# Soft-MoE dispatch with its four phases in another order, and the second batch's transposes and splits at later steps

### What is the reference?

```python
def ffn(x, norm_g, norm_b, slot_g, slot_b, scale, slot_embeds, Wg, bg, Wu, bu, Wd, bd):
    x = _layernorm(x, norm_g, norm_b)                       # 2 x 2048 x 128
    se = _layernorm(slot_embeds, slot_g, slot_b) * scale    # 16 experts x 64 slots x 128
    logits = jnp.einsum('bnd,esd->bnes', x, se)
    dispatch = jax.nn.softmax(logits, axis=1)               # over the 2048 tokens
    combine = jax.nn.softmax(logits.reshape(B, N, -1), axis=-1)
    slots = jnp.einsum('bnd,bnes->besd', x, dispatch)
    gate = gelu(einsum('besd,edf->besf', slots, Wg) + bg)
    up = einsum('besd,edf->besf', slots, Wu) + bu
    eout = einsum('besf,efo->beso', gate * up, Wd) + bd
    return jnp.einsum('bns,bso->bno', combine, eout)
```

### Which lines change?

Phases go through both slot halves of batch 0 and then both of batch 1, where they went through both batches of one half and then of the other. The four groups of batch 1 are transposed at steps 3, 6, 9 and 12 in place of 0, 2, 5 and 8. Their splits on GpSimd move from ahead of steps 2, 5, 8 and 11 to ahead of steps 17, 20, 24 and 28. The logits of steps 0 to 3 wait for group n's low part in place of all four. The wait of the first experts for their slots asks for three finished phases, not two.

```diff
-        PHASES = [(b, h) for h in range(2) for b in range(BATCH)]
+        PHASES = [(b, h) for b in range(BATCH) for h in range(2)]
...
         def group_step(c4):
-            return max(0, 3 * c4 - 1)
+            return 3 * (c4 + 1)
...
                 if n < BANKS:
-                    pe.wait_ge(tokens.xT_ready, tokens.HALF)
+                    pe.wait_ge(tokens.xT_ready, n + 1)
                 else:
                     wait_bank_read(pe, n - BANKS)
                 if t == 0:
                     pe.wait_ge(row_ready, p + 1)
                     pe.wait_ge(tokens.xT_ready, (b + 1) * tokens.HALF)
...
             def slots_ready(pe, j):
                 if j % CHUNKS == 0:
-                    pe.wait_ge(slots_low, 2 if j < CHUNKS else NP)
+                    pe.wait_ge(slots_low, NP - 1 if j < CHUNKS else NP)
...
-            early = {2: 4, 5: 5, 8: 6, 11: 7}
+            early = {TILES + 1: 4, TILES + 4: 5, TILES + 8: 6, TILES + 12: 7}
```

### Where does the old version spend its time?

How to read it: one execution, slowest core, us unless ns; L and a number is a source line. 1 busy time by engine, 2 the same in 40 slices (tenths; PEclk the granted TensorE clock), 3 DMA queues, 4 the chain that set the end, 5 groups by cost and what they waited for, 6 DMA issues and landing times. The chain is left out here.

```text
span 915.4 us, 17996 instructions
## 1 busy us (share of the span) xinstructions
PE 829.0 (91%) x5819; PEld 536.5 (59%) x5819; DVE 649.9 (71%) x1573; ACT 601.1 (66%) x1324; POOL 445.0 (49%) x371
## 2 busy tenths in 40 slices
PE   2759999998789999989999799999789999989998
PEld 2538777776534444666667466665334444766665
DVE  5746777776476666478786499999766575578774
ACT  2756766666337667788888454543347667888887
POOL 2127888888583222332222398989573222322222
PEclk9869999999699999999999799999899999999999
DMA  5010111111000000000000000000000000000001
GB/s 152 1 34 18 37 50 37 34 34 35 1 1 1 1 1 1 2 1 2 2 1 1 1 1 0 0 0 0 1 1 1 1 1 1 2 1 25 24 19 30
DMA packets 18557, 12.74 MB, mean 14 GB/s; under 512 B 3204, under 2 KB 17976, under 8 KB 18488
## 3 DMA queue, kind: packets, MB, share of 16 engines
q1 hardware_dynamic: 15784, 9.23, 3.5%
q0 software_dynamic: 544, 2.10, 0.7%
q10 hardware_dynamic: 2160, 0.53, 0.3%
HBM read 9.76 MB, written 2.10 MB: 13 GB/s over the span
## 5 line engine op out<-in xcount | busy, mean ns | idle before, releaser
L820 POOL TENSOR_TENSOR moe_el<-moe_e,moe_eh 128x512 f16<-128x512 f32 x42 | 48.6, 1158 | 158.4 <-ACT moe_e L804 158.4
L1230 POOL TENSOR_TENSOR moe_el<-moe_e,moe_eh 128x512 f16<-128x512 f32 x42 | 48.6, 1156 | 154.4 <-ACT moe_e L1175 154.4
L1084 DVE TENSOR_REDUCE moe_mx<-moe_M 128x1 f32<-128x512 f32 x128 | 82.9, 685 | 35.2 <-PE moe_M L948 35.2
L801 ACT ACTIVATE moe_eh<-moe_L,sc 128x512 f16<-128x512 f32 x128 | 87.9, 687 | 26.8 <-PE moe_L L681 25.7
L1172 ACT ACTIVATE moe_eh<-moe_L 128x512 f16<-128x512 f32 x128 | 76.3, 596 | 33.6 <-PE moe_L L938 33.6
L748 DVE TENSOR_REDUCE moe_comb_mx<-moe_M 128x1 f32<-128x512 f32 x112 | 75.6, 684 | 13.9 <-PE moe_M L656 13.9
L1944 PE MATMUL att_CUM<-att_kv,upto 128*128 128x360 f32 (+1 forms) x192 | 79.4, 509 | 0.9 <-POOL att_kv L2026 0.3
L1102 DVE TENSOR_TENSOR moe_el<-moe_L,moe_eh 128x512 f16<-128x512 f32 x86 | 58.2, 683 | 30.8 <-ACT moe_L L1178 30.8
L2026 POOL TENSOR_TENSOR att_kv<-att_qk,att_vx 128x1152 f32<-128x1152 f32 x32 | 69.6, 2174 | 20.8 <-DVE att_qk L2053 18.3
L736 DVE TENSOR_TENSOR moe_el<-moe_L,moe_eh 128x512 f16<-128x512 f32 x86 | 59.1, 688 | 28.5 <-ACT moe_L L808 28.3
L808 ACT ACTIVATE moe_L<-moe_L,sc 128x512 f32<-128x512 f32 x86 | 56.9, 662 | 2.8
(11 more groups left out here) (349 smaller groups left out, 2570.2 us busy)
## 6 DMA issues: line engine op xcount, KB each, us to landing
x_res<-in_x_dram POOLq DMA_DIRECT2D x2, 1024.0 KB, 11.2
ssm_ew<-in_Wg SPq DMA_DIRECT2D x16, 128.0 KB, 2.1
ssm_ew<-in_Wu SPq DMA_DIRECT2D x16, 128.0 KB, 2.2
ssm_ew<-in_Wd SPq DMA_DIRECT2D x16, 128.0 KB, 2.2
out<-x_res SPq DMA_DIRECT2D x16, 128.0 KB, 1.8
se_nat<-in_slot_embeds ACTq DMA_DIRECT2D x1, 512.0 KB, 4.9
wp_nat<-in_in_proj_w SPq DMA_DIRECT2D x1, 384.0 KB
wout_nat<-in_out_proj_w SPq DMA_DIRECT2D x1, 128.0 KB
```

The costliest lines, as they stand in the source:

```text
L801: nc.scalar.activation(self.eh[:, r, :], bank[:, :], ACT.Exp, bias=c.sc[:, k:k + 1]).then_inc(self.exp_hi, 1)
L1084: last = nc.vector.tensor_reduce(mx[:, j, c4:c4 + 1], MB[i % 2][:, :], AX.X, ALU.max).then_inc(maxed, 1)
```

### How long did it take before?

| what | value |
|---|---|
| median of three executions | 913.96 us |
| the profiled execution: its time, its span | 917.07 us, 915.4 us |
| TensorE, VectorE, ScalarE, GpSimd busy, share of the span | 91%, 71%, 66%, 49% |
| TensorE busy in 286 to 310 us (second phase of the first MoE) | 23.75 of 24.00 us |
| ScalarE, VectorE, GpSimd busy in the same 24 us | 17.16, 15.13, 6.03 us |
| granted TensorE clock in it | 1.00 |
| first logits of dispatch, first and second MoE | 260.8 us, 669.1 us |
| turning the maxima into a row (L975), eight matmuls | 1.03 us |
| one group's split on GpSimd (L399 and L400) | 0.61 + 1.16 us |

### What was expected?

TensorE was taken to bound dispatch. Its phase 0 waits were to go from 2.9 to 5.9 us, 3.0 more in each MoE, 6 in all, with 5.2 taken for overlap: 919.2 us, range 915 to 922.5 us.

### What happened to the run time?

The kernel needs nearly the same time, 0.36% more.

The changed kernel takes 917.18 us (median; 915.32 to 921.25), the kernel before 913.89 us (912.58 to 917.26). The ratio is 1.0036, 95% interval 1.0026 to 1.0046: slower by 3.3 us, 2.4 to 4.2.

What follows compares the result with a forecast made beforehand.

Steps and rivals of the forecast that it cites:

- TensorE bounds dispatch: In dispatch's second phase TensorE is busy 23.75 of 24.00 us; making it wait is paid in full.
- the phase order costs nothing: In dispatch, the new order of phases leaves the number of matmuls alone.
- the first logits gain nothing: At the start of dispatch, step 0 still waits for all four groups, so the softer wait saves nothing.
- the later splits: Moving batch 1's splits out of phase 0 leaves a GpSimd that is idle for most of the time.
- each of the four groups would now make TensorE wait: Steps 3, 6, 9, 12: low part ends about 2.6 us after the transposes; TensorE has 1.1 to 1.3 us of work.
- 5.9 us in place of 2.9: TensorE's waits in phase 0 of dispatch, after and before the change: 3.0 us more in each MoE.
- small ones: Small TensorE waits in phase 0, besides those at steps 3, 6, 9 and 12: 0.5 us in all.
- The sum of 6 us for both MoEs: Added TensorE waits in phase 0 of dispatch, 3.0 us in each MoE.
- 5.2 taken: Whole kernel: 5.2 us of loss taken for 6, as some may overlap, giving 919.2 us.
- the range: Forecast range for the whole kernel's time: 915 to 922.5 us.
- the side given the smaller chance of the two: Whole kernel's time within 0.5%: chance 0.42, against 0.52 for slower by over 0.5%.
- The named way to the other side: Phase 0: VectorE has caught up, a group costs only 0.4 us; 1.3 us less in each MoE, 911.4 us.

### Why was the prediction right on the direction and too high on the size?

The main cause of the measured outcome, 917.18 us against 913.89, is where the four groups of batch 1 fall. They went to steps 3, 6, 9 and 12, at which VectorE also makes the low part of the exponentials (what their f16 part leaves out) and has it in line behind its part of the group, the lowering. TensorE, the engine that bounds dispatch, then waits for it four times: 1.14, 1.35, 1.14 and 0.50 us, 4.1 us, in place of 2.9 us at the old steps. That is 1.2 us in each of the two MoEs, and each dispatch with its experts got 1.2 us longer. With the groups alone put back to steps 0, 2, 5 and 8 the waits were 2.9 us again, both stages had their old length, and the kernel took 914.9 us, ratio 1.0011 (0.9999 to 1.0023). With the groups one step earlier, at steps 2, 5, 8 and 11, it took 912.05 us, and with VectorE's low part put ahead of the lowering at the new steps 912.24 us: both faster than before.

Point by point:

- That TensorE bounds dispatch and that what makes it wait is paid in full: right. Its waits as the profile lists them, 2.9, 4.1, 2.0 and 2.2 us, go with stages of 138.2, 139.4, 137.3 and 137.2 us (before; after; groups one step earlier; low part first). Counted from the start of one matmul to the start of the next, what it loses is 4.4, 5.6, 3.4 and 3.3 us (estimates from the start times), which follows the stages to 0.1 us.
- That the phase order costs nothing and the first logits gain nothing: right. The first logits still wait for the fourth group, 0.90 us at the start of each dispatch, as before.
- That the later splits (batch 1's tokens into two f16 parts, on GpSimd) cost and save nothing: nearly. With them alone put back into phase 0 the stages were 0.6 us longer, through one low part of GpSimd's that came late at step 2. The later splits are a small saving, too small for the times to show (917.83 against 917.18 us).
- That each of the four groups would now make TensorE wait, as the group at step 0 did, because VectorE's low part ends about 2.6 us after the transposes: right. The last collecting matmul starts 2.60 to 2.61 us after them at each of the four steps, as it did at step 0 before (2.60).
- That the waits would be 1.3, 1.5 and 1.5 us at steps 3, 6 and 9, 1.1 at step 12 and 0.5 of small ones, 5.9 us in place of 2.9: this is the step that was mis-sized, 3.0 us more where 1.2 was measured. The larger error is that the two figures were counted in different ways. The 5.9 was worked out from start to start, as 2.6 us less the work that TensorE starts in them. The 2.9 was read from the profile's list of waits, which counts from the listed end of the matmul before (0.38 us behind its start, where the next can start after 0.22) and leaves out short delays. Counted alike, it is 5.6 in place of 4.4: the 5.9 was 0.3 too high, the 2.9 was 1.5 too low.
- Within the 5.9, steps 3 and 6 came out as forecast, 1.30 and 1.51 us from start to start. Step 9 was 1.30 and not 1.5, as two matmuls for the maxima run there and not one. Step 12 was 0.66 and not 1.1, as the turn of the maxima fills 0.97 us (from 286.69 to 287.66). Of small ones there were two of 0.27 us, at steps 4 and 10, with no bracket in the profile, and some of 0.1; the three listed waits for the maxima (1.0 us) went away.
- The sum of 6 us for both MoEs, 5.2 taken, 919.2 us: 2.4 us by the traces, 3.3 (2.4 to 4.2) by the times. Taking 5.2 for 6 had no row behind it and moved the forecast the right way. The time lay within the range, and the change stayed within 0.5%, the side given the smaller chance of the two.
- The named way to the other side, where a group costs only 0.4 us at its new step and the loss of the wait at step 0 is the net effect, is not what happened at steps 3, 6, 9 and 12. It is what happened with the groups at steps 2, 5, 8 and 11, where the gain of 1.3 us in each MoE that it forecast came out as 0.9 (138.2 to 137.3 us).

Open: the times put the loss at 3.3 us and the traces show 2.4. With the groups put back the ratio was 1.0011, 1.0 us, with an interval that reaches to none, while both stages had their old length. What lies outside the stages scatters by more than that: ahead of the first logits, where no edit reaches, the six profiled executions took 260.8, 258.6, 256.6, 256.7, 258.4 and 258.8 us. Each kernel has one trace, so whether the 0.9 us is scatter or a real cost outside the stages was not settled.

The Trainium skill ("Perfetto Trace Analysis", section "Optimization Strategy") says that a gap which repeats on the engine that should be saturated can mean that there isn't enough memory to allot the next tile. Here such a gap repeated at every third step and its reason was another: with the same buffers, putting one VectorE instruction ahead of another took the waits in each dispatch from 4.1 to 2.2 us.

### What carries over to other kernels?

In a software pipeline in which each engine has a fixed order, side work that passes through several engines costs at the step where its last part stands ahead of something the bounding engine is about to need; count who makes what in that step before placing it. Here every third step's low part was another engine's, and moving the side work by one step was worth about 5 us of 917 by the times (912.05 against 917.18 us) and 4.3 by the stages. When waits are added up for a forecast, count the old and the new ones in the same way, best from start to start. Where the steps can't be chosen, put the instruction whose input is long ready ahead of the one that waits for the side work; that alone took 2.2 us off each of the two stages here.

### What did the runs show of the hardware?

Two VectorE instructions of 0.68 us each, with nothing to wait for in between, start 0.60 us apart (the lowering at 266.93, the low part at 267.54): adding full durations along a chain on one engine overstates it by nearly 0.1 us for each link. The same holds for TensorE's matmuls of 128x512, listed at 0.38 us and started 0.21 to 0.22 us apart (266.55 and 266.76): a wait behind such a matmul is listed about 0.16 us shorter than the time that it costs (1.14 for 1.30), and one of 0.27 us was not listed at all.
